# A graph-attention layer: three column blocks instead of two, with GpSimd making a quarter of the weights

### What does this kernel compute?

```python
# x (4096, 64), adj (4096, 4096) int32 of 0 and 1, W (64, 64), a (128, 1)
Wh = h @ W                                   # h is x
a1, a2 = (a[:F_OUT, 0], a[F_OUT:, 0])
e = (Wh @ a1)[:, None] + (Wh @ a2)[None, :]
e = jax.nn.leaky_relu(e, negative_slope=0.2)
scores = jnp.where(adj > 0, e, jnp.float32(NEG_INF))
attention = jax.nn.softmax(scores, axis=1)
h_prime = attention @ Wh
x = _layernorm(x + jax.nn.elu(h_prime), axis=-1)
```

### What was edited?

- The two blocks become three: A of 2048 columns (32 loads of one 128 x 2048 tile), then B and C of 1024 columns each (16 loads, each of two tiles of 128 x 1024 that are fetched as runs of 256 columns). The split of the last four loads and the early sums go; the tail is C, in two parts of four tiles.
- VectorE and ScalarE handle three quarters of each tile. The last quarter is GpSimd's: it clips r to [q, 1], clips the int32 adj entries to 0 or 1, and multiplies the two, for every load but the first.
- r is no longer a table in SBUF. Its values for each block stand in one row per quarter, and matmuls with a one-hot matrix (`pick`) spread them over the partitions into PSUM, where VectorE reads them. ScalarE copies the last quarter to SBUF for GpSimd.
- Matmuls of a load go denominator first. In B and C they are 256 columns wide, twice as many.
- The prologue makes both score rows in one set of matmuls and finds the maximum through a diagonal matrix. The epilogue reuses buffers, takes the denominator first, and is spread over other loads.

The core of the diff:

```diff
-PART_TILES = (8, 4, 4)
-PIECES = ((0,), (1, 2))
...
+A_LOADS = 32
+HALF_LOADS = 16
+B_FROM = A_LOADS
+C_FROM = A_LOADS + HALF_LOADS
+TOTAL = A_LOADS + 2 * HALF_LOADS
+SUM_BANKS = ((3, 4, 5), (0, 1, 2), (5, 6, 7))
+R_BANK = (0, 6, 3)
+LOW, HIGH, DEN = range(3)
+SMALL = 3
+Z_BANKS = (6, 7)
+OWN_BANKS = (4, 5)
 SPARE = (6, 7)
+PARTS = ((0, 0, 8), (0, 8, 8), (1, 0, 8), (2, 0, 4), (2, 4, 4))
+TAIL = (3, 4)
+TURN_AT = (33, 35, 49)
+DIVIDE_AT = (34, 37, 50)
+EXTEND_AT = (34, 37, 50)
+ADD_H_AT = (36, 40, 52)
+EXP_AT = (39, 42, 54)
+ADD_EXP_AT = (38, 41, 53)
+AVERAGE_AT = (39, 43, 54)
+CENTRE_AT = (41, 44, 55)
+SQUARE_AT = (45, 48, 59)
+SUM_SQ_AT = (44, 46, 58)
+SCALE_AT = (46, 49, 60)
+WH_AT = (None, 0, 3, 4)
+TURN_WH_AT = (0, 1, 4, 5)
+WEIGH_AT = (2, 6)
+SUM_X_AT = 8
+SPREAD_X_AT = 9
+MEAN_AT = 12
+R_B_AT = 24
+R_C_AT = 44
...
+        def tiles_of(n):
+            if n < B_FROM:
+                return ((n, 0),)
+            pair = (n - B_FROM) % HALF_LOADS
+            return ((2 * pair, 0), (2 * pair + 1, HALF))
+        def dve_cols(t, n):
+            k = len(tiles_of(n))
+            return t.rearrange("p (a n) -> p a n", a=k)[:, :, 0:BLOCK // k * 3 // 4]
...
+            for n in range(RING, TOTAL):
+                sp.wait_ge(mask_ready, masked(n - RING))
+                if n > RING:
+                    sp.wait_ge(edges_ready, n - RING)
+                if n < B_FROM:
+                    sp.dma_start(ring[:, n % RING, :], adj[0, n]).then_inc(adj_landed[n % RING], 16)
+                    continue
+                first = HALF // QUARTERS * (block_of(n) - 1)
+                for jt, at in tiles_of(n):
+                    sp.dma_start(ring[:, n % RING, at:at + HALF].rearrange("p (c n) -> p c n", c=QUARTERS),
+                                 adj[1, jt].rearrange("p (c n) -> p c n", c=QUARTERS)
+                                 [:, :, first:first + HALF // QUARTERS]).then_inc(adj_landed[n % RING], 16)
...
+            def cap(n):
+                if n >= 3:
+                    pool.wait_ge(own_probs_ready, n - 2)
+                blk = block_of(n)
+                pool.wait_ge(r_own_ready, blk + 1)
+                cols = r_own[blk].shape[1]
+                for i, (jt, _) in enumerate(tiles_of(n)):
+                    pool.tensor_scalar(capped[:, n % 2, i * cols:(i + 1) * cols], r_own[blk][:, :], 1.0,
+                                       q[:, jt:jt + 1], ALU.min, ALU.max).then_inc(capped_ready, 1)
+            def capped_of(n):
+                return n if n < B_FROM else B_FROM - 1 + 2 * (n - B_FROM + 1)
+            def own_cols(t, n):
+                k = len(tiles_of(n))
+                each = BLOCK // k
+                return t.rearrange("p (a n) -> p a n", a=k)[:, :, each - BANK // k:each]
+            def find_edges(n):
+                if n >= 3:
+                    pool.wait_ge(own_probs_ready, n - 2)
+                pool.wait_ge(adj_landed[n % RING], landed(n))
+                pool.tensor_scalar(by_tile(edges[:, n % 2, :], n), own_cols(ring[:, n % RING, :], n), 1.0, 0.0,
+                                   ALU.min, ALU.max).then_inc(edges_ready, 1)
+            def by_tile(t, n):
+                return t.rearrange("p (a n) -> p a n", a=len(tiles_of(n)))
+            def own_weights(n):
+                pool.wait_ge(capped_ready, capped_of(n))
+                pool.wait_ge(edges_ready, n)
+                if n >= PROBS:
+                    pool.wait_ge(probs_used, n - PROBS + 1)
+                pool.tensor_tensor(own_cols(probs[:, n % PROBS, :], n),
+                                   by_tile(capped[:, n % 2, :], n), by_tile(edges[:, n % 2, :], n), ALU.mult)\
+                    .then_inc(own_probs_ready, 1)
...
+            for n in range(1, TOTAL):
+                if n + 1 < TOTAL:
+                    cap(n + 1)
+                    find_edges(n + 1)
+                own_weights(n)
+                if n == WEIGH_AT[0]:
+                    weigh(slice(OWN, JH), 2)
+                if n == WEIGH_AT[1]:
+                    weigh(slice(JH, JT), 4)
+                if n == EXTEND_AT[0]:
+                    pool.wait_ge(edgeless_ready, 1)
+                    pool.wait_ge(xn_landed, 16)
+                for p in range(TAIL[0]):
+                    if n == EXTEND_AT[p]:
+                        extend_x(p)
+                    if n == CENTRE_AT[p]:
+                        centre(p)
+                    if n == SCALE_AT[p]:
+                        scale(p)
+            for p in TAIL:
+                extend_x(p)
...
-                dve.scalar_tensor_tensor(out=probs[:, slot % PROBS, :], in0=r[:, b * BLOCK:(b + 1) * BLOCK],
-                                         scalar=q[:, bass.ds(jt, 1)], in1=mask[:, slot % MASKS, :],
-                                         op0=ALU.max, op1=ALU.min).then_inc(probs_ready, 1)
...
+            def weights(n):
+                blk = block_of(n)
+                dve.wait_ge(mask_ready, masked(n))
+                if n >= PROBS:
                     dve.wait_ge(probs_used, n - PROBS + 1)
+                if n >= B_FROM:
+                    dve.wait_ge(r_ready, (8, 12)[blk - 1])
+                for jt, at in tiles_of(n):
+                    wide = (BLOCK if blk == 0 else HALF) * 3 // 4
+                    made = dve.scalar_tensor_tensor(out=probs[:, n % PROBS, at:at + wide],
+                                                    in0=banks[:, R_BANK[blk] * BANK:R_BANK[blk] * BANK + wide],
+                                                    scalar=q[:, jt:jt + 1], in1=mask[:, n % MASKS, at:at + wide],
+                                                    op0=ALU.max, op1=ALU.min)
+                made.then_inc(probs_ready, 1)
...
+            def spread_r(blk, c, bank, first, cols, at):
+                half, row = c // 2, (0 if blk == 0 else 2) + c % 2
+                pe.matmul(ps[:, bank, first:first + cols], pick[quarter(row), :], e_rows[quarter(row), half, at:at + cols],
+                          start=True, stop=True).then_inc(r_ready, 1)
+            def add_load(n):
+                blk = block_of(n)
+                if n:
+                    pe.wait_ge(probs_ready, n)
+                    pe.wait_ge(own_probs_ready, n)
+                tiles = tiles_of(n)
+                wide = BLOCK // len(tiles) // QUARTERS
+                first, last = tiles[0][0] == 0, tiles[-1][0] == JT - 1
+                for i, (jt, at) in enumerate(tiles):
+                    for part in (DEN, LOW, HIGH):
+                        for c in range(QUARTERS):
+                            if n == 0 and part == DEN and c:
+                                pe.wait_ge(first_ready, (1, 1, 2, 3)[c])
+                            mm = pe.matmul(ps[quarter(c), SUM_BANKS[blk][part], 0:wide],
+                                           v[:, jt, part * SQUARE:(part + 1) * SQUARE],
+                                           probs[:, n % PROBS, at + c * wide:at + (c + 1) * wide],
+                                           start=(jt == 0), stop=(jt == JT - 1))
+                        if jt == JT - 1 and part != HIGH:
+                            mm.then_inc(sums_ready, 1)
+                mm.then_inc(probs_used, 1)
...
+            pe.wait_ge(e_capped, 1)
+            spread_r(0, 0, 0, 0, BANK, 0)
+            spread_r(0, 1, 1, 0, BANK, 0)
+            pe.wait_ge(e_capped, 2)
+            spread_r(0, 2, 2, 0, BANK, 0)
+            spread_r(0, 3, 7, 0, BANK, 0)
+            make_wh(0, 0, SPARE[0], OWN * SQUARE, BANK, wh_made)
...
+            for step in (turn_den, turn_low, turn_high):
+                for p in TAIL:
+                    step(p)
+            for step in (divide, add_h, add_exp, average, centre, sum_squares):
+                for p in TAIL:
+                    step(p)
+            for p in TAIL:
                 invert(p)
+                scale(p)
...
```

More of the change, by code:

```diff
@@ L83, in gat_layer @@
     N = 2 * xt.shape[1]
-    LOADS = adj.shape[1]
-    JT = LOADS
+    JT = adj.shape[1]
     JH = JT // 2
     V = D + SQUARE
[L88 to L96, removed]
+    HALF = BLOCK // 2
+    assert 2 * D == P and 2 * SQUARE == D and N == BLOCKS * BLOCK and JT == A_LOADS == 2 * HALF_LOADS
     with ExitStack() as ctx:
@@ L198, in gat_layer @@
+        edges_ready = sem("edges_ready")
+        own_probs_ready = sem("own_probs_ready")
+        sums_ready = sem("sums_ready")
         probs_used = sem("probs_used")
-        early_turned = sem("early_turned")
         dev_tried = sem("dev_tried")
[L202 to L213, removed]
@@ L214, in gat_layer @@
-        DVE_STEPS = VAR
-        ISO_ELU, XE, RSTD = range(1, 4)
[L216 to L244, removed]
+        def sem_by_part(name):
+            return [sem(f"{name}{p}") for p in range(len(PARTS))]
+        dve_steps = sem_by_part("dve_steps")
+        pool_steps = sem_by_part("pool_steps")
+        act_steps = sem_by_part("act_steps")
+        centred = sem_by_part("centred")
@@ L246, in over_cols, with x_cols @@
         def over_cols(per_tile):
```

(202 more changed lines are left out.)

647 lines of the change are left out of this document (227 added, 420 removed).

### What did one profiled run look like?

The page is one execution under the profiler, slowest core; times in us unless marked ns, Lnnn a source line. Parts: engine busy times, 40 slices in busy tenths (PEclk is TensorE's granted clock), DMA queues, the critical chain, the costliest instruction groups (busy, mean ns, idle before and its releaser), DMA issues.

```text
span 211.4 us, 4260 instructions
## 1 busy us (share of the span) xinstructions
PE 187.3 (89%) x1718; PEld 60.9 (29%) x1718; DVE 192.7 (91%) x192; ACT 138.4 (65%) x103; POOL 41.1 (19%) x34
## 2 busy tenths in 40 slices
PE   7898998999999999999999997999999999996000
PEld 6232323332332322322332321222222222453000
DVE  0469989999999999997899999999999999999994
ACT  2277799969887778722999374786787764631142
POOL 2030030000000000000007483000000079606660
PEclk9999999999999999999999999999999999999555
DMA  5999999999999999999999999999997653100002
GB/s 167 347 431 423 422 425 429 428 425 423 423 433 420 425 428 426 425 423 428 431 419 429 426 423 428 428 423 428 425 387 261 205 201 149 50 3 0 0 0 99
DMA packets 14896, 70.63 MB, mean 334 GB/s; under 512 B 1312, under 2 KB 6048, under 8 KB 7328
## 3 DMA queue, kind: packets, MB, share of 16 engines
q1 hardware_dynamic: 14880, 70.39, 81.2%
HBM read 69.34 MB, written 1.05 MB: 333 GB/s over the span
## 4 chain that ended last, share of the span: by engine, by line
PE 39%; DVE 34%; issue 14%; ACT 6%; DMA 2%; POOL 2%; DVEq 0%; SPq 0%; ACTq 0%; POOLq 0%
PE ps L787 37%; DVE probs L474 20%; ACT mask L370 4%; DMA xt_s<-in_xt 2%; DVE probs L490 2%; DVE res_s L561 1%; DVE row_sum L566 1%; PE ps L752 1%; POOL xe_s L326 1%; DVE sq_sum L581 1%; PE ps L736 1%; DVE res_s L554 1%; DVE cent_s L575 1%; DVE den_s L518 1%; POOL xe_s L329 1%
## 5 line engine op out<-in xcount | busy, mean ns | idle before, releaser
L787 PE MATMUL ps<-probs,v 128*32 128x512 f32 x1440 | 157.7, 594 | 4.1 <-DVE probs L474 3.3
L474 DVE SCALAR_TENSOR_TENSOR probs<-r,q,mask 128x2048 f32<-128x2048 f32 x59 | 139.5, 2385 | 5.8 <-ACT mask L370 2.9
L370 ACT ACTIVATE mask<-ring 128x2048 bf16<-128x2048 int32 x59 | 110.9, 1905 | 23.6 <-DVE probs L474 15.7
L787 PEld LDWEIGHTS ps<-probs,v 128*32 128x32 f32 x1440 | 45.8, 110 | 114.8 <-issue 93.3
L326 POOL TENSOR_TENSOR xe_s<-edgeless_elu,iso 128x256 f32<-128x256 f32 (+1 forms) x6 | 9.8, 1626 | 93.3 <-DVE den L531 93.3
L341 POOL TENSOR_TENSOR rstd<-var,minus_half 128x8 f32<-128x8 f32 (+1 forms) x4 | 10.5, 2621 | 43.3 <-DVE var L584 43.0
L381 ACT ACTIVATE mask<-ring 128x1024 bf16<-128x1024 int32 x8 | 8.5, 1058 | 7.1 <-DVE probs L474 5.7
L800 PE MATMUL ps<-probs,v 128*32 128x256 f32 x192 | 10.5, 379 | 0.0
L490 DVE SCALAR_TENSOR_TENSOR probs<-r,q,mask 128x1024 f32<-128x1024 f32 x8 | 10.1, 1320 | 0.0
L329 POOL TENSOR_TENSOR xe_s<-xe_s,xn_s 128x256 f32<-128x256 f32 (+1 forms) x6 | 9.7, 1620 | 0.5
L386 ACT ACTIVATE exp_s<-h_s 128x256 f32<-128x256 f32 (+1 forms) x6 | 2.9, 481 | 9.7 <-DVE h_s L547 9.7
(11 more groups left out here) (72 smaller groups left out, 73.9 us busy)
## 6 DMA issues: line engine op xcount, KB each, us to landing
ring<-in_adj SPq DMA_DIRECT2D x59, 1024.0 KB, 14.5
ring<-in_adj SPq DMA_DIRECT2D x8, 512.0 KB, 4.1
xt_s<-in_xt SPq DMA_DIRECT2D x2, 512.0 KB, 5.0
ring<-in_adj SPq DMA_DIRECT2D x4, 256.0 KB, 6.8
xn_s<-in_xn SPq DMA_DIRECT2D x2, 512.0 KB, 12.6
out<-cent_s SPq DMA_DIRECT2D x2, 256.0 KB, 2.5
out<-cent_s SPq DMA_DIRECT2D x4, 128.0 KB, 1.9
weights_s<-in_weights SPq DMA_DIRECT2D x1, 129.0 KB, 2.1
```

The lines of the kernel that those rows point to most:

```text
L370: act.activation(mask[:, slot % MASKS, :], ring[:, slot, :], ACT.Relu).then_inc(mask_ready, 1)
L474: dve.scalar_tensor_tensor(out=probs[:, slot % PROBS, :], in0=r[:, b * BLOCK:(b + 1) * BLOCK], scalar=q[:, bass.ds(jt, 1)], in1=mask[:, sl ...
L787: mm = pe.matmul(ps[quarter(c), SETS[b][part], :], v[:, jt, quarter(part)], probs[:, n % PROBS, c * BANK:(c + 1) * BANK], start=(jt == 0), ...
```

### What were the times without the change?

| | |
|---|---|
| time, median of 3 runs | 213.96 us (213.56 to 214.76) |
| span of the profiled execution | 211.4 us |
| TensorE busy | 187.3 us (89%) |
| VectorE busy | 192.7 us (91%) |
| ScalarE busy | 138.4 us (65%) |
| GpSimd busy | 41.1 us (19%) |
| DMA queue of the loads | 81.2% of the span, 70.39 MB |
| chain that ended last | TensorE 39%, VectorE 34% of the span |

### What was predicted before the run?

TensorE was taken to bound the kernel's middle. Stream minus 3 and tail minus 7.5 gave 203.5 us with TensorE alone binding; 4 to 5 us added for GpSimd in the last 32 loads made 208 us, range 200 to 224.

### Did it help?

New time over old: 1.0916, so slower.

The changed kernel takes 233.34 us (median of 4 runs, 232.23 to 234.46), the kernel before 214.2 us in the runs beside it: ratio 1.0916, 95% interval 1.0845 to 1.0987. It is 9% slower.

What follows compares the result with a forecast made beforehand.

Steps and rivals of the forecast that it cites:

- VectorE was not the limit: Stream: TensorE binds the middle; faster VectorE (about 1.8 us a load) pays only at epilogue hold-ups and the ends; minus 3.
- the tail: After the last matmul: only 1024 columns remain, nothing to add; 17.8 us today, minus 7.5.
- GpSimd would cease to wait for VectorE's weights: GpSimd's stream: waits behind VectorE (2.72 us for a 0.61 us operation) should mostly go, as r comes from PSUM.
- GpSimd's time for a load: Stream: three more operations, 2.3 us a load under TensorE's 2.6; last 32 loads 32 x 2.35 + 18 = 93 us.
- The multiplication: GpSimd's two-input operation on each load's last quarter: 1.04 us on 512 columns.
- The cap in B and C: GpSimd's clipping of r in the last 32 loads: 0.05 us allowed for it, within 2.35 us a load.
- The one-input passes themselves: GpSimd's one-input passes over 512 columns in each load: between 0.55 and 1.0 us each.
- TensorE's end: End of the stream: TensorE would end near 191 us, against 193.6 us before; minus 3.
- the first load: Start: the new chain lets it begin near 17.9 us, its last quarter ready only near 21; little won.
- the matmuls for the loads: TensorE's stream: 64 loads at about 2.6 us, 166.4 us.
- the matmuls for r and Wh: TensorE's added work in the stream, spreading r and Wh: some 6.5 us.
- The other side: GpSimd: one-input passes 0.9 us each, 2.9 a load, pace everywhere, about 228 us; no own chance, slower overall 0.34.

### Why was the prediction wrong?

**The main cause.** GpSimd became the engine that sets the pace. It makes the last quarter of every load's weights in three passes (0.69, 0.62 and 1.29 us), with a period of 2.64 us in block A and 2.86 us in B and C, where TensorE's is about 2.6, and does 18 us of epilogue operations besides. It is busy from 19.1 to 216.2 us, and TensorE ends at 221.6 us instead of 193.6. Nearly all of the loss arises in B and C: TensorE is through with A's matmuls by 110 us, and with GpSimd's passes cut by 108 us. With its three passes cut to eight columns a tile and its epilogue work moved to VectorE the kernel takes 208.5 us instead of 233.3: GpSimd's part costs 24.9 us, and all else in the change gains 5 us or so. Cutting one of the three passes alone brings 214.5 us; leaving out its epilogue operations alone, except the power, brings 221.8 us.

**What held: VectorE was not the limit.** The prediction said that a faster VectorE pays only at the ends and where its epilogue holds the stream back. VectorE's weights for a load of A took 1.81 us instead of 2.39, as forecast, and its busy time fell by 39 us. Yet even with GpSimd's passes cut TensorE's last matmul ends at 196.3 us, not before the 193.6 us of the kernel before.

**What held: the tail.** It was forecast to shrink by 7.5 us. After the last matmul 10.6 us follow instead of 17.8.

**What held: GpSimd would cease to wait for VectorE's weights.** With r in PSUM, GpSimd's 1.28 us operation keeps its length beside them; before, a 0.61 us operation beside weights with two SBUF inputs lasted 2.72 us. The Trainium skill's page "SBUF — State Buffer", section "Who interferes with whom", says the same: a VectorE instruction with at most one SBUF input, outside the two-port modes, does not contend with GpSimd. The traces agree, with those numbers.

**The step that failed: GpSimd's time for a load.** The sum used 2.3 us a load in A and 2.35 in B and C. Measured: 2.64 and 2.86. Over the 32 loads of B and C that is (2.86 - 2.35) x 32 = 16 us. Over A it is 11 us, but there all but some 2 us fall within TensorE's own time. Two terms were too small:

- The multiplication. It was priced at 1.04 us from a row with 512 columns, but that operation had one full input and one value per 64 columns. With two full inputs it takes 1.29 us. The trace of before held a warning: at 256 columns GpSimd's addition of two full inputs took 0.73 us and, right after it, its operation on spread values 0.61 us; the two rows (start us, duration us, what) stand below. The Trainium skill's page "GPSIMD Engine Reference", section 3.1, puts a two-input operation at about 2.6 cycles an element and blames the read port; no run here tells the cycles, but 1.29 us against 0.69 us for a one-input pass over the same columns agrees with its order.

```profile
124.86 0.73 POOL L329 TENSOR_TENSOR xe_s<-xe_s,xn_s 128x256 f32<-128x256 f32 x1
125.56 0.61 POOL L326 TENSOR_TENSOR xe_s<-edgeless_elu,iso 128x256 f32<-128x256 f32 x1
```

- The cap in B and C. It runs as two instructions of 256 columns, 0.93 us together against 0.69 for one of 512; the sum allowed 0.05 for it.

The one-input passes themselves (0.69 and 0.62 us) lay where the prediction put them, between 0.55 and 1.0; the sum had about 1.26 us for the two together, which is 0.05 too little. So GpSimd's stream of B and C took about 113 us (from 102.9 to 216.2) instead of 93: 32 x 2.86 = 92 for the loads, 18 for the epilogue, some 3 for passes stretched beside VectorE operations with two SBUF inputs.

**A step that failed less: TensorE's end.** It was forecast at 191 us with TensorE alone binding. With GpSimd's passes cut and its epilogue work on VectorE it is 196.3 us: the first load starts at 19.5 us, not 17.9; the matmuls for the loads are busy 169.1 us, not 166.4; and TensorE waits 3.3 us for VectorE's weights, which the sum had at nothing. Against that, what is left for the matmuls for r and Wh is about 4.3 us (196.3 - 19.5 - 169.1 - 3.4 us of idle time), not 6.5. So that run took 208.5 us and not 203.5. At least one wait of 1.5 us in it comes from the epilogue work that was moved to VectorE, and no run shows how low the change would go without it.

**After GpSimd's last multiplication** TensorE needs another 5.4 us, where one load takes it 2.6. GpSimd has no cap and no edge pass left before the last multiplication and makes it right behind the one before (2.51 us for the two), so TensorE is more than one load behind. And TensorE had just idled 2.66 us, and its granted clock then stood at 0.50, the 1.2 GHz level, from 212.3 to 215 us: 28 instructions took 2.7 us that at the rate of the next 2 us (43 instructions) would have taken 1.3. That is 1.4 us.

**The other side, as the prediction had it,** was one-input passes of 0.9 us, 2.9 us a load everywhere, 228 us. The time came out beyond that for the same engine's sake, though the dear pass was the two-input one. Its own sum was short as well: 64 loads of 2.9 us and 18 us of epilogue make 204 us of GpSimd's time, 7 us more than the 197 us that its stream took here, so by these terms the time would have been some 240 us, by estimate. A period of 2.3 us under TensorE's 2.6 left a margin of 0.3 us that rested on a pass never seen in the trace and on a row of another shape; a range up to 224 and 60% for faster were too sure.

**Not a cause.** Block B and C's runs of 256 columns lower DMA from 408 to 349 GB/s while it is busy. Fetching the same amount in long runs left the time at 233.1 us, and at 208.6 us with GpSimd's passes cut. The half-width matmuls were not tried alone; with GpSimd's passes cut the loads' matmuls are busy 169.1 us against 168.2 us before (157.7 + 10.5), so the kernel can hardly lose more than 1 us by them.

### What carries over to other kernels?

Before a share of every tile goes to a third engine, add up that engine's passes at the price of their own shape (number of full inputs, number of instructions), plus everything else that it must do in the same stretch, and compare the sum with the period of the engine that sets the pace. Relief for an engine that is not that one gained nothing by itself here. And when work moves from GpSimd to VectorE, count what it stretches there: 13 us moved gained 7.6 us, while the same work left out gained 11.6 us.

### What did the runs show of the hardware?

- GpSimd, beside VectorE instructions with one SBUF input: a pass over 512 float32 columns with one input 0.69 us, from int32 0.62 us, a multiplication with two full inputs 1.29 us, two instructions of 256 columns 0.93 us. At 8 columns a cap still took 298 ns in the mean, against 710 ns at 512 columns and 514 ns at 256: most of so short an operation is a fixed cost.
- VectorE operations with two SBUF inputs stretch a GpSimd pass that reads SBUF. In the kernel before, a GpSimd operation of 0.61 us lasted 2.72 beside weights of 2.34 us. In the run with the moved epilogue a pair of caps of 0.93 us lasted 1.98 and the edge pass after it 1.04 instead of 0.62, 1.5 us more in all, beside three VectorE operations of 2.14 us together; over 32 loads the caps lost 5 us. The section of the Trainium skill named above says that a VectorE instruction with two SBUF inputs contends with a GpSimd instruction that reads SBUF, and calls the shared ports an exclusive lock. These traces agree with the contention, and the first case lost about the whole length of the VectorE instruction.
- DMA from HBM, by length of the contiguous run: 8 KB 420 GB/s, 4 KB 408, 1 KB 349, each with the DMA share at 1.0 or above.
- Idle times of nearly the same length did not cost the same. After 2.66 us without work TensorE's granted clock was 0.50 for about 3 us: 28 matmul instructions in 2.7 us, then 43 in 2.0 us. After 2.73 us it was 0.59 in the mean over the next 2.8 us, with 32 instructions; but after 2.74 us, earlier in the same trace, it stayed at 1.00, with 48 instructions in as long a time. Rows of the changed kernel, first the starts with the idle time before them, then the stretches (length, busy us and instructions, granted clock, DMA share, GB/s):

```profile
120.52 2.80 PE L698 MATMUL ps<-probs,v 128*32 128x256 f32 x48 [2.74 <-POOL probs L319]
132.69 3.62 PE L698 MATMUL ps<-probs,v 128*32 128x256 f32 x36 [2.73 <-POOL probs L319]
...
120.50:123.30 2.80, 2.78 (x48) 1.00 1.09 350
132.70:135.50 2.80, 2.80 (x32) 0.59 1.02 330
```
